# A two-layer graph network kernel: first bias by matmul, one wide eviction, a VectorE low part, and later edge transposes

## The chip, the cores and the metric

The kernel runs on one core of one Trainium2 chip. The metric is the device time of one execution in microseconds (us). The engines are called PE (TensorE), DVE (VectorE), ACT (ScalarE), POOL (GpSimd) and SP (SyncE), as in the profile.

## What is computed

A block of a graph network with a layer norm in front and a residual around it: 100000 nodes of 256 features, 25000 edges sorted by destination, 16 relations, all in float32.

```python
h = jnp.maximum(_layernorm(x, axis=-1), 0.0)
x = x + _L0_gnn_ref(h, edge_index, edge_type_16, W1, root1, bias1, W2, root2, bias2)
# _L0_gnn_ref:
x = jax.nn.relu(rgcn_layer(node_emb, src, dst, edge_type, W1, root1, bias1))
x = rgcn_layer(x, src, dst, edge_type, W2, root2, bias2)
# rgcn_layer:
out0 = x @ root + bias
s = jax.ops.segment_sum(xj * mask[:, None], dst, num_segments=N)      # per relation
cnt = jax.ops.segment_sum(mask, dst, num_segments=N)
h = s / jnp.maximum(cnt, 1.0)[:, None]
out = out + jnp.einsum('nbi,bio->nbo', hb, Wr).reshape(N, d)           # 64 blocks of 4x4
```

## The kernel before, in words

After a setup that makes index tables and splits the weights, there are two passes over groups of 512 nodes and pairs of 128-edge tiles: 196 groups (GROUPS), the first 98 of them (PAIRS) with layer one's edges, the other 98 with layer two's. A third loop of 98 pairs then corrects the rows of nodes that have incoming edges. The span has the three loops at about 160 to 1560, 1560 to 2880 and 2880 to 3466 us.

In a step g of the first two loops (function `step` of each engine), the nodes of a group are handled as if they had no edges: layer norm (`node_stats`, `node_std`, `node_root`, `node_norm`, two groups ahead), transposes to feature-major form (`turn_nodes`, one ahead), layer one (`layer_one`, halves m = 0 and 1 of the output features), relu, layer two (`layer_two`, halves a = 0 and 1 of the rows), residual and store. To keep precision, float32 matrices are split into a high part, rounded by the write, and a low part, the rest. `layer_one` has three terms (root_hi x h_hi, root_lo x h_hi, root_hi x h_lo), and `layer_two` has them too as parts 0, 1 and 2. Low parts: `hT_lo` is made on DVE from PSUM (`low_part`), `o1T_lo` on POOL (`low_parts`, line 672) from `o1T` and `o1T_hi`, which ACT evicts (`save_o1`, line 917) with the bias as a column, one pair for each half.

Beside this the step treats 256 edges. PE expands the relation's blocks from a one-hot matrix (`expand`), DVE multiplies them with the source features (`product`, line 810) and sums (`message`), and PE adds up equal destinations (`aggregate`, with masks `same_dst` and `carried` of `dst_masks`, lines 845 and 846) one step later. ACT evicts these as `sums`, and makes `he` (`edge_norm`, in layer one) and `h_scaled`. In layer one the sources are gathered by POOL (`xe`), normalised, transposed by PE (`eT_done`) into P1[0], evicted as `hTe`, multiplied by root1 into P1[1] (`eP_done`), evicted as `psrc_out` (`psrc_ready`) and stored. In layer two POOL reads a table, gathers rows of the first sums (`sum_in`), and adds them to the stored product (`he`, line 736).

No planner is at work: the order of each engine is the order in which its `step` is written, and engines meet at semaphores (`waits`). `P1` is the PSUM pair psum[1], which layer one, the edge transposes and the source product share. The order of PE in a layer-one step is: layer_one 0; expand 0, aggregate 0; layer_one 1, aggregate 1; edge transposes; turn_nodes; layer_two parts 0 and 1; expand 1; source product; layer_two part 2. The order of ACT is: save_o1 of half 0; sums; he; h_scaled; sums; save_o1 of half 1; nstd; hTe; hT_hi; hn; estd; psrc_out; out1.

Of the kernel before, what the change touches and what calls it, by code (L numbers as in the profile page):

```python
# [24 lines left out]
P = 128  # L25
# [3 lines left out]
def build(nc, x, src, dst, edge_type, w1, root1, bias1, w2, root2, bias2, out):  # L29
# [21 lines left out]
    with ctx:  # L51
# [21 lines left out]
        last_part = sb("last_part", [P, 1])  # L73
        ones = sb("ones", [P, P], BF16)
        relation_of_part = sb("relation_of_part", [P, 1])
# [457 lines left out]
        hn_ready, xT_done, hT_ready = sem("hn_ready"), sem("xT_done"), sem("hT_ready")  # L533
        o1_ready, out1_saved = sem("o1_ready"), sem("out1_saved")
        res1_ready = sem("res1_ready")
# [54 lines left out]
        with nc.Block() as block:  # L590
# [62 lines left out]
            def _(pool):  # L653
# [12 lines left out]

                def low_parts(g):

                    for m in range(K):

                        waits(pool, "pool", (o1_hi_ready, 2 * g + m + 1), (o1_ready, 2 * g + m + 1), (mm2_done, 2 * g))
                        nc.gpsimd.tensor_tensor(o1T_lo[:, m, :, :].rearrange("f q p -> f (q p)"),  # L672
                                                o1T[:, m, :, :].rearrange("f q p -> f (q p)"),
                                                o1T_hi[:, m, :, :].bitcast(F32).rearrange("f q p -> f (q p)"),
                                                op=ALU.subtract).then_inc(o1_lo_ready, 1)

                def residual(g):
# [9 lines left out]
                def step1(g):  # L687
                    if next_edges(g):
                        source_indices(g + 1)

                        waits(pool, "pool", (source_ready, g + 2), (he_ready, g + 1))
                        gather_x()
                    low_parts(g)

                    waits(pool, "pool", (table_scattered, 32 * g))
                    nc.gpsimd.tensor_copy(idx_out[:, :], out_col[:, bass.ds(2 * g, 2)]).then_inc(idx_ready, 1)
                    nc.gpsimd.tensor_copy(idx_edge[:, :], edge_col[:, bass.ds(2 * g, 2)]).then_inc(idx_ready, 1)  # L697
                    waits(pool, "pool", (idx_ready, 2 * g + 2))
# [39 lines left out]
                def step2(g):  # L738
                    ahead = not isinstance(g, int) or g + 1 < GROUPS
                    if ahead:  # L740
                        gather_sum1(g + 1)
                    low_parts(g)
# [19 lines left out]
            def _(dve):  # L762
# [58 lines left out]
                def low_part(n):  # L821


                    waits(dve, "dve", (hT_hi_ready, n + 1), (mm1_done, 2 * n))
                    V.tensor_tensor(hT_lo[:, :, :, :].rearrange("f k q p -> f q k p"),  # L825
                                    psum[0][:, :].rearrange("f (q k p) -> f q k p", q=Q, k=K),
                                    hT_hi[:, :, :, :].bitcast(F32).rearrange("f k q p -> f q k p"),
                                    op=ALU.subtract).then_inc(hT_ready, 1)

                def row(g, tiles, kind):  # L830
# [18 lines left out]
                def step(g, layer):  # L849
# [37 lines left out]
            def _(act):  # L887
# [18 lines left out]
                def save_hT(n):  # L906


                    waits(act, "act", (xT_done, n + 1), (mm1_done, 2 * n))
# [22 lines left out]
                def step(g, layer):  # L932
                    known = isinstance(g, int)
                    save_o1(g, 0)
                    if sums_left(g):
# [9 lines left out]
                    if sums_left(g):  # L945
                        save_sums(g - 1, 1)
                    save_o1(g, 1)
# [10 lines left out]
                    if layer == 1 and next_edges(g):  # L958
                        edge_std(g + 1)
                    if layer == 1:  # L960

# [18 lines left out]
            def _(pe):  # L980
                mm, T = nc.tensor.matmul, nc.tensor.transpose

                def turn_nodes(n):
# [9 lines left out]
                    last.then_inc(xT_done, 1)  # L993

                def layer_one(g, m):
                    terms = [(k, w, h) for w, h in ((root1_hi, hT_hi), (root1_lo, hT_hi), (root1_hi, hT_lo)) for k in range(K)]
                    for n, (k, w, h) in enumerate(terms):
                        last = mm(P1[m][:, :], w[:, k, m * P:(m + 1) * P], h[:, k, :, :].rearrange("f q p -> f (q p)"),  # L998
                                  start=(n == 0), stop=(n == len(terms) - 1))
                    last.then_inc(mm1_done, 1)  # L1000

                def layer_two(g, a, parts):

                    if 0 in parts:

                        waits(pe, "pe", ((res_ready, out1_saved)[a], g))
                        mm(OUT[a][:, :], ones[:, :], bias2_parts[:, :], start=True, stop=False, skip_group_check=True)
                    for part in parts:
# [22 lines left out]
                def step(g, layer):  # L1031
                    known = isinstance(g, int)
                    ahead = not known or g + 1 < GROUPS

                    waits(pe, "pe", (hT_ready, g + 1), (o1_ready, 2 * g - 1),
                          (hTe_ready, g if layer == 1 else PAIRS))
                    layer_one(g, 0)
# [3 lines left out]
                    if sums_left(g):  # L1041
                        aggregate(g - 1, 0)
                    waits(pe, "pe", (o1_ready, 2 * g), (psrc_ready, g if layer == 1 else PAIRS))
                    layer_one(g, 1)
                    if sums_left(g):
                        aggregate(g - 1, 1)
                    if layer == 1:

                        waits(pe, "pe", (he_ready, g + 1), (o1_ready, 2 * g + 1))
                        for u in range(2):  # L1050
                            for k in range(K):
                                last = T(P1[0][:, (u * K + k) * P:(u * K + k + 1) * P], he[:, u, k * P:(k + 1) * P], ident[:, :])
                        last.then_inc(eT_done, 1)
                    if ahead:
                        turn_nodes(g + 1)

                    waits(pe, "pe", (o1_hi_ready, 2 * g + 2))
                    layer_two(g, 0, (0, 1))
                    layer_two(g, 1, (0, 1))
                    waits(pe, "pe", (prod_done, 2 * g + 1))  # L1060
                    expand(g, 1, layer)
                    if layer == 1:
                        waits(pe, "pe", (hTe_ready, g + 1))
                        for u in range(2):
                            o = P1[1][:, u * D:(u + 1) * D]
                            mm(o, ones[:, :], bias1_parts[:, :], start=True, stop=False)
# [3 lines left out]
                    waits(pe, "pe", (o1_lo_ready, 2 * g + 2))  # L1070
                    layer_two(g, 0, (2,))
                    layer_two(g, 1, (2,))
                    if sums_now(g):
# [52 lines left out]
        with nc.Block() as block:  # L1126
# [165 lines left out]
            def _(pe):  # L1292
                mm, T = nc.tensor.matmul, nc.tensor.transpose

                def step(i, r):
# [24 lines left out]
                    if in_list(j, 0):  # L1320

                        waits(pe, "pe", (o3, j + 1), (o_lo3, j + 1), (fin3, j - 1))
                        mm(OUT[h][:, :], ones[:, :], bias2_parts[:, :], start=True, stop=False, skip_group_check=True)
                        for part, (o1, w) in enumerate(((o1T_hi, root2_hi), (o1T_hi, root2_lo), (o1T_lo, root2_hi))):
# [31 lines left out]
```

## Time and profile before

| | us |
|---|---|
| median of 3 runs | 3460.75 |
| lowest to highest | 3452.23 to 3460.78 |
| span of the profiled execution | 3466.0 |

The page gives busy times for each engine, DVE 88%, PE 79%, POOL 65%, ACT 59% of the span. It shows the DMA engines at 0.4 to 0.5 of their time through the first loops and the granted PE clock at nearly full speed throughout. In a timeline row stand the start, the duration, engine and line, the operation, what it writes and reads, and the count of merged instructions (for merged ones the duration is that of all). The bracket tells how long the engine was idle before it, and what released it.

### The profile page before, as it was taken

To read this page: it belongs to the slowest core of one execution; us is meant where nothing else is said; L and a number is where in the kernel's file an instruction comes from. 1 tells how busy PE (TensorE), PEld (TensorE's weight loads), DVE (VectorE), ACT (ScalarE), POOL (GpSimd) and SP (SyncE) were. 2 spreads that over 40 slices of the span, in tenths; PEclk is the share of its full clock that TensorE was granted. 3 is DMA by queue.
4 is the path that set the end of the run, shared out by engine and by line. 5 is a ranking of instruction groups with operands and counts; after the bars stand their busy time and mean duration, and the time that the engine had idled before them with its cause. 6 is when DMAs were issued, how large, how long until landed. Compare 5 with 4: busy or idle time off the path is not lost. (4 is left out here: it accounts for less than half of the span.)

```text
span 3466.0 us, 78922 instructions
## 1 busy us (share of the span) xinstructions
PE 2727.4 (79%) x16136; PEld 2236.2 (65%) x16381; DVE 3041.8 (88%) x6149; ACT 2040.0 (59%) x4215; POOL 2237.0 (65%) x2502
## 2 busy tenths in 40 slices
PE   0488888888888888877777777787787786888886
PEld 0377776677766667766666666666665665777776
DVE  6799999999999999978999999899999995666665
ACT  0366666666666666655555555555555554565564
POOL 7255555555555555556666666666666665888886
PEclk9999999999999999999999999999999998999999
DMA  0344444444444444444555555555555544555554
GB/s 18 105 146 146 145 146 146 146 146 146 145 145 145 145 146 147 147 139 139 161 153 161 152 157 151 152 157 152 159 155 152 161 149 148 182 178 178 181 182 128
DMA packets 298896, 514.61 MB, mean 148 GB/s; under 512 B 44509, under 2 KB 198360, under 8 KB 298865
## 3 DMA queue, kind: packets, MB, share of 16 engines
q1 hardware_dynamic: 248688, 414.45, 38.3%
q0 software_dynamic: 50176, 99.82, 10.6%
q8 instruction: 11, 0.18, 0.0%
q14 instruction: 21, 0.16, 0.0%
HBM read 310.31 MB, written 207.03 MB: 149 GB/s over the span
## 5 line engine op out<-in xcount | busy, mean ns | idle before, releaser
L903 ACT ACTIVATE hn<-x_sb,nnmr,nrstd 128x256 f32 (+1 forms) x784 | 407.2, 590 | 686.3 <-DVE nnmr L796 684.4
L845 DVE TENSOR_SCALAR carried<-rows,dcols,last_part 128x128 f32 (+1 forms) x392 | 707.0, 1804 | 33.4 <-PE banks L1029 16.8
L810 DVE TENSOR_TENSOR prod<-banks,h_scaled 128x1024 f32<-128x1024 f32 x392 | 477.0, 1217 | 85.3 <-issue 47.4
L672 POOL TENSOR_TENSOR o1T_lo<-o1T,o1T_hi 128x512 fp32r<-128x512 f32 x392 | 494.8, 1288 | 11.4 <-ACT o1T L917 8.0
L998 PE MATMUL banks<-hT_hi,root_hi 128*128 128x512 f32 x784 | 305.4, 471 | 219.7 <-DVE hT_lo L825 219.7
L818 DVE TENSOR_REDUCE msg<-prod 128x256 f32<-128x1024 f32 x392 | 467.1, 1192 | 0.2 <-DVE prod L810 0.2
L664 POOL DMA_INDIRECT xe<-in_x,idx_src x196 | 193.2, 986 | 297.0 <-ACT he L929 266.1
L681 POOL TENSOR_TENSOR x_sb<-out,x_sb 128x512 f32 (+1 forms) x196 | 251.3, 1282 | 192.3 <-ACT out L966 190.6
L1012 PE MATMUL banks<-root_hi,o1T_hi 128*128 128x256 f32 x1568 | 327.3, 331 | 12.5 <-issue 1.1
L998 PEld LDWEIGHTS banks<-hT_hi,root_hi 128*128 128x128 f32 x784 | 135.7, 193 | 264.5 <-issue 254.2
L1020 PE MATMUL banks<-w_parts,onehot 128*128 128x512 bf16 x686 | 216.8, 386 | 113.5 <-DVE onehot L839 103.5
L917 ACT ACTIVATE o1T_hi<-banks,bias_col 128x512 fp32r<-128x512 f32 x392 | 267.8, 683 | 61.5 <-PE banks L998 59.7
L992 PE MATMUL banks<-ident,hn 128*128 128x128 f32 x1568 | 231.1, 278 | 80.6 <-ACT sums L923 66.7
L771 DVE BATCH_NORM_STATS2 nbn<-x_sb 128x6 f32 (+1 forms) x784 | 272.3, 405 | 5.2 <-DMA x_sb<-in_x 5.0
L701 POOL DMA_INDIRECT last_edge_of<-idx_edge,idx_out x196 | 197.2, 1006 | 123.4 <-POOL idx_edge L697 87.6
L1012 PE MATMUL banks<-root_hi,o1T_lo 128*128 128x256 f32 x1568 | 244.2, 297 | 37.6 <-POOL o1T_lo L672 37.6
L943 ACT ACTIVATE h_scaled<-he,icols 128x256 f32<-128x256 f32 x392 | 178.0, 501 | 155.8 <-POOL he L736 141.7
L917 ACT ACTIVATE o1T<-banks,bias_col 128x512 f32<-128x512 f32 x392 | 269.4, 687 | 0.0
L719 POOL DMA_INDIRECT idx_sum<-last_edge_of,idx_src x196 | 190.6, 973 | 114.5 <-POOL idx_src L716 78.5
L727 POOL DMA_INDIRECT sum_in<-sum,idx_sum x196 | 188.1, 960 | 110.8 <-POOL he L736 76.1
L1012 PEld LDWEIGHTS banks<-root_hi,o1T_lo 128*128 128x128 f32 x1568 | 206.4, 188 | 80.9 <-issue 73.3
L992 PEld LDWEIGHTS banks<-ident,hn 128*128 128x128 f32 x1568 | 178.4, 142 | 119.9 <-issue 100.9
(178 smaller groups left out, 7440.2 us busy)
## 6 DMA issues: line engine op xcount, KB each, us to landing
x_sb<-in_x SPq DMA_DIRECT2D x196, 512.0 KB, 4.5
out<-x_sb SPq DMA_DIRECT2D x196, 512.0 KB
rows<-edge_rows SPq DMA_DIRECT2D x196, 256.0 KB
sum<-sums SPq DMA_DIRECT2D x196, 256.0 KB
p_src<-psrc_out SPq DMA_DIRECT2D x98, 256.0 KB, 2.2
psrc_in<-p_src SPq DMA_DIRECT2D x98, 256.0 KB
s1d<-sum SPq DMA_DIRECT2D x98, 256.0 KB, 3.0
s2d<-sum SPq DMA_DIRECT2D x98, 256.0 KB
```

What stands on the lines that cost most here:

```text
L672: nc.gpsimd.tensor_tensor(o1T_lo[:, m, :, :].rearrange("f q p -> f (q p)"), o1T[:, m, :, :].rearrange("f q p -> f (q p)"), o1T_hi[:, m, :, ...
L681: nc.gpsimd.tensor_tensor(x_g, out1[:, :], x_g, op=ALU.add).then_inc(res1_ready, 1)
L771: last = V.bn_stats(nbn[:, q, :], x_n[:, q, :])
L810: V.tensor_tensor(prod[:, :].rearrange("p (b o i) -> p b o i", o=DB, i=DB), psum[3][:, :].rearrange("p (b o i) -> p b o i", o=DB, i=DB), h ...
L818: V.tensor_reduce(out=msg[:, u, :], in_=prod[:, :].rearrange("p (n i) -> p n i", i=DB), axis=AX.X, op=ALU.add).then_inc(msg_ready, 1)
L845: V.tensor_scalar(carried[:, u, :], dst_row, dcols[:, u:u + 1], last_part[:, :], ALU.is_equal, ALU.mult)
L903: last = A(hn[:, q, :], x_n[:, q, :], ACT.Relu, scale=nrstd[:, q:q + 1], bias=nnmr[:, q:q + 1])
L917: A(o[:, m, :, :].rearrange("f q p -> f (q p)"), P1[m][:, :], ACT.Relu, bias=bias1_col[:, m:m + 1]).then_inc(ready, 1)
L992: last = T(XT[q // 2][:, at:at + P], hn[:, q, k * P:(k + 1) * P], ident[:, :])
L998: last = mm(P1[m][:, :], w[:, k, m * P:(m + 1) * P], h[:, k, :, :].rearrange("f q p -> f (q p)"), start=(n == 0), stop=(n == len(terms) - 1))
L1012: last = mm(OUT[a][:, (q % 2) * D:(q % 2 + 1) * D], o1[:, k, q, :], w[:, k, :], start=False, stop=(part == 2 and k == K - 1), skip_group_c ...
L1020: last = mm(WX[half][:, :], onehot[:, u, :], w_parts[layer - 1][:, half * 512:half * 512 + 512], start=True, stop=True)
```

## The change

`bias1` comes into layer one as a first matmul of each half (`bias_one`: bias parts against 512 columns of ones), and both halves are signalled by one semaphore. ACT evicts both halves in one pass of 128x1024 with relu, as `o1T_hi` alone. DVE makes `o1T_lo` from PSUM in one instruction (`o1_low_part`: max with 0, then subtract), between `nnmr` and `hT_lo`. POOL's `low_parts` goes. PE makes the edge transposes behind layer_two's parts 0 and 1 and expand 1, then layer_two part 2, then the source product. ACT evicts `hTe` behind `estd` and not ahead of `hT_hi`. The wait for `psrc_ready` moves from the second half of layer one to the head of PE's step.

```diff
-        ones = sb("ones", [P, P], BF16)
+        ones = sb("ones", [P, 2 * D], BF16)
...
-                def low_parts(g):
-                    for m in range(K):
-                        waits(pool, "pool", (o1_hi_ready, 2 * g + m + 1), (o1_ready, 2 * g + m + 1), (mm2_done, 2 * g))
-                        nc.gpsimd.tensor_tensor(o1T_lo[:, m, :, :].rearrange("f q p -> f (q p)"),
...
-                    low_parts(g)
...
+                def o1_low_part(g):
+
+                    waits(dve, "dve", (o1_hi_ready, g + 1), (mm2_done, 2 * g))
+                    V.scalar_tensor_tensor(out=o1T_lo[:, :, :, :].rearrange("f k q p -> f (k q p)"), in0=psum[1][:, :], scalar=0.0,
+                                           in1=o1T_hi[:, :, :, :].bitcast(F32).rearrange("f k q p -> f (k q p)"),
+                                           op0=ALU.max, op1=ALU.subtract).then_inc(o1_lo_ready, 1)
...
                         message(g, 0)
+                    o1_low_part(g)
                     if not known or g + 1 < GROUPS:
                         low_part(g + 1)
...
-                def save_o1(g, m):
-                    waits(act, "act", (mm1_done, 2 * g + m + 1), (mm2_done, 2 * g), (o1_lo_ready, 2 * g))
-                    for o, ready in ((o1T_hi, o1_hi_ready), (o1T, o1_ready)):
-                        A(o[:, m, :, :].rearrange("f q p -> f (q p)"), P1[m][:, :], ACT.Relu,
-                          bias=bias1_col[:, m:m + 1]).then_inc(ready, 1)
+                def save_o1(g):
+                    waits(act, "act", (mm1_done, g + 1), (mm2_done, 2 * g), (o1_lo_ready, g))
+                    A(o1T_hi[:, :, :, :].rearrange("f k q p -> f (k q p)"), psum[1][:, :], ACT.Relu).then_inc(o1_hi_ready, 1)
...
                     if not known or g + 2 < GROUPS:
                         node_std(g + 2)
-                    if layer == 1:
-                        waits(act, "act", (eT_done, g + 1), (eP_done, g))
-                        A(hTe[:, :, :, :].rearrange("f u k p -> f (u k p)"), P1[0][:, :], ACT.Copy).then_inc(hTe_ready, 1)
                     if not known or g + 1 < GROUPS:
                         save_hT(g + 1)
...
                         edge_std(g + 1)
                     if layer == 1:
+                        waits(act, "act", (eT_done, g + 1), (eP_done, g))
+                        A(hTe[:, :, :, :].rearrange("f u k p -> f (u k p)"), P1[0][:, :], ACT.Copy).then_inc(hTe_ready, 1)
...
+                def bias_one(m):
+                    mm(P1[m][:, :], bias1_parts[:, m * P:(m + 1) * P], ones[:, :], start=True, stop=False)
...
-                    waits(pe, "pe", (hT_ready, g + 1), (o1_ready, 2 * g - 1),
-                          (hTe_ready, g if layer == 1 else PAIRS))
+                    waits(pe, "pe", (hT_ready, g + 1), (o1_lo_ready, g), (psrc_ready, g if layer == 1 else PAIRS))
+                    bias_one(0)
+                    bias_one(1)
                     layer_one(g, 0)
...
-                    waits(pe, "pe", (o1_ready, 2 * g), (psrc_ready, g if layer == 1 else PAIRS))
                     layer_one(g, 1)
                     if sums_left(g):
                         aggregate(g - 1, 1)
+                    if ahead:
+                        turn_nodes(g + 1)
+
+                    waits(pe, "pe", (o1_hi_ready, g + 1))
+                    layer_two(g, 0, (0, 1))
+                    layer_two(g, 1, (0, 1))
+                    waits(pe, "pe", (prod_done, 2 * g + 1))
+                    expand(g, 1, layer)
+                    waits(pe, "pe", (o1_lo_ready, g + 1))
                     if layer == 1:
-                        waits(pe, "pe", (he_ready, g + 1), (o1_ready, 2 * g + 1))
+                        waits(pe, "pe", (he_ready, g + 1))
                         for u in range(2):
                             for k in range(K):
                                 last = T(P1[0][:, (u * K + k) * P:(u * K + k + 1) * P], he[:, u, k * P:(k + 1) * P], ident[:, :])
                         last.then_inc(eT_done, 1)
...
+                    layer_two(g, 0, (2,))
+                    layer_two(g, 1, (2,))
                     if layer == 1:
                         waits(pe, "pe", (hTe_ready, g + 1))
```

## Rows read from the trace of the kernel before

**Rows 1.** The page, busy us (share of the span) and instructions of each engine

```profile
PE 2727.4 (79%) x16136; PEld 2236.2 (65%) x16381; DVE 3041.8 (88%) x6149; ACT 2040.0 (59%) x4215; POOL 2237.0 (65%) x2502
```

**Rows 2.** Busy time by stretch, one of each layer; columns as in the head row

```profile
core 0: us, PE busy (x) PEld busy (x) DVE busy (x) ACT busy (x) POOL busy (x), PEclk, DMA share, GB/s
300.00:1500.00 1200.00, 1047.70 (x5929) 841.32 (x6010) 1151.68 (x2418) 815.44 (x1668) 693.52 (x836) 1.00 0.46 146
1700.00:2500.00 800.00, 627.96 (x3379) 491.31 (x3436) 750.28 (x1361) 452.42 (x885) 538.29 (x533) 0.97 0.54 156
```

**Rows 3.** Groups by line and shape, 300 to 1500 us: busy us, mean ns | idle before

```profile
L845 DVE TENSOR_SCALAR carried<-rows,dcols,last_part 128x128 f32 x167 | 309.5, 1853 | 14.7 <-PE banks L1029 14.7
```

**Rows 4.** Timeline of one layer-one step and the start of the next

```profile
800.75 1.21 DVE L810 TENSOR_TENSOR prod<-banks,h_scaled 128x1024 f32<-128x1024 f32 x1
...
801.62 0.97 POOL L664 DMA_INDIRECT xe<-in_x,idx_src  x1 [0.30 <-ACT o1T_hi L917]
...
801.89 3.32 DVE L845 TENSOR_SCALAR carried<-rows,dcols,last_part 128x128 f32 x1
802.02 0.60 ACT L953 ACTIVATE hTe<-banks 128x512 f32<-128x512 f32 x1
...
802.60 2.52 POOL L672 TENSOR_TENSOR o1T_lo<-o1T,o1T_hi 128x512 fp32r<-128x512 f32 x2
...
804.43 0.27 PE L1066 MATMUL banks<-bias_parts,ones 128*128 128x256 bf16 x1
...
805.52 1.03 PE L1068 MATMUL banks<-root_sb,hTe 128*128 128x256 f32 x4
...
806.66 1.21 DVE L825 TENSOR_TENSOR hT_lo<-banks,hT_hi 128x1024 fp32r<-128x1024 f32 x1
807.00 2.08 ACT L903 ACTIVATE hn<-x_sb,nnmr,nrstd 128x256 f32 x4 [3.47 <-DVE nnmr L796]
...
808.12 0.70 PE L998 MATMUL banks<-hT_hi,root_hi 128*128 128x512 f32 x2 [0.63 <-DVE hT_lo L825]
...
808.68 0.25 DVE L786 BATCH_NORM_AGGREGATE emv<-ebn 128x2 f32<-128x6 f32 x2
...
809.07 0.29 ACT L896 ACTIVATE estd<-emv,eps_col 128x2 f32<-128x2 f32 x1
809.12 0.63 PE L998 MATMUL banks<-hT_lo,root_hi 128*128 128x512 f32 x2
809.27 0.58 ACT L963 ACTIVATE psrc_out<-banks 128x512 f32<-128x512 f32 x1
...
810.80 0.59 PE L1020 MATMUL banks<-w_parts,onehot 128*128 128x512 bf16 x2 [1.06 <-DVE onehot L839]
...
811.66 0.59 PE L1029 MATMUL banks<-sums,carried 128*128 128x256 f32 x2
...
812.46 0.38 ACT L923 ACTIVATE sums<-banks 128x256 f32<-128x256 f32 x1 [0.96 <-PE banks L1029]
...
815.11 1.21 DVE L810 TENSOR_TENSOR prod<-banks,h_scaled 128x1024 f32<-128x1024 f32 x1
```

**Rows 5.** Timeline of POOL in one step of layer two

```profile
2208.56 1.29 POOL L736 TENSOR_TENSOR he<-psrc_in,sum_in 128x512 f32<-128x512 f32 x1
...
2211.93 0.95 POOL L727 DMA_INDIRECT sum_in<-sum,idx_sum  x1 [0.30 <-ACT o1T_hi L917]
...
2217.57 0.18 POOL L716 COPY idx_src<-src_col 128x2 int32 x1 [2.16 <-issue]
...
2222.06 1.27 POOL L736 TENSOR_TENSOR he<-psrc_in,sum_in 128x512 f32<-128x512 f32 x1
```

**Rows 6.** Timeline at the first step of layer two

```profile
1565.14 0.95 POOL L727 DMA_INDIRECT sum_in<-sum,idx_sum  x1 [0.30 <-ACT o1T L917]
...
1565.27 0.34 DVE L845 TENSOR_SCALAR carried<-rows,dcols,last_part 128x128 f32<-128x128 f32 x1
1565.53 3.25 DVE L846 SCALAR_TENSOR_TENSOR same_dst<-rows,dcols,upper 128x128 f32<-128x128 f32 x1
```

**Rows 7.** Busy time in a stretch of a layer-two step; columns as in rows 2

```profile
2214.00:2214.90 0.90, 0.90 (x8) 0.55 (x6) 0.90 (x1) 0.00 (x0) 0.90 (x2) 1.00 0.97 177
```

More of the change, by code:

```diff
@@ L533, in build @@
         hn_ready, xT_done, hT_ready = sem("hn_ready"), sem("xT_done"), sem("hT_ready")
-        o1_ready, out1_saved = sem("o1_ready"), sem("out1_saved")
+        out1_saved = sem("out1_saved")
         res1_ready = sem("res1_ready")
@@ L665, in gather_x @@
                                                 in_offset=at(idx_src[:, u:u + 1])).then_inc(xe_gathered, 16)
-                def low_parts(g):
-                    for m in range(K):
-                        waits(pool, "pool", (o1_hi_ready, 2 * g + m + 1), (o1_ready, 2 * g + m + 1), (mm2_done, 2 * g))
-                        nc.gpsimd.tensor_tensor(o1T_lo[:, m, :, :].rearrange("f q p -> f (q p)"),
-                                                o1T[:, m, :, :].rearrange("f q p -> f (q p)"),
-                                                o1T_hi[:, m, :, :].bitcast(F32).rearrange("f q p -> f (q p)"),
-                                                op=ALU.subtract).then_inc(o1_lo_ready, 1)
                 def residual(g):
@@ L741, in step2 @@
                         gather_sum1(g + 1)
-                    low_parts(g)
                     if not isinstance(g, int) or g + 2 < GROUPS:
@@ L821, in low_part @@
                 def low_part(n):
-                    waits(dve, "dve", (hT_hi_ready, n + 1), (mm1_done, 2 * n))
+                    waits(dve, "dve", (hT_hi_ready, n + 1), (mm1_done, n))
                     V.tensor_tensor(hT_lo[:, :, :, :].rearrange("f k q p -> f q k p"),
@@ L906, in save_hT @@
                 def save_hT(n):
-                    waits(act, "act", (xT_done, n + 1), (mm1_done, 2 * n))
+                    waits(act, "act", (xT_done, n + 1), (mm1_done, n))
                     A(hT_hi[:, :, :, :].rearrange("f k q p -> f q k p"),
                       psum[0][:, :].rearrange("f (q k p) -> f q k p", q=Q, k=K), ACT.Copy).then_inc(hT_hi_ready, 1)
-                def save_o1(g, m):
-                    waits(act, "act", (mm1_done, 2 * g + m + 1), (mm2_done, 2 * g), (o1_lo_ready, 2 * g))
-                    for o, ready in ((o1T_hi, o1_hi_ready), (o1T, o1_ready)):
-                        A(o[:, m, :, :].rearrange("f q p -> f (q p)"), P1[m][:, :], ACT.Relu,
-                          bias=bias1_col[:, m:m + 1]).then_inc(ready, 1)
+                def save_o1(g):
+                    waits(act, "act", (mm1_done, g + 1), (mm2_done, 2 * g), (o1_lo_ready, g))
+                    A(o1T_hi[:, :, :, :].rearrange("f k q p -> f (k q p)"), psum[1][:, :], ACT.Relu).then_inc(o1_hi_ready, 1)
                 def save_sums(g, u):
@@ L933, in step @@
                     known = isinstance(g, int)
-                    save_o1(g, 0)
                     if sums_left(g):
@@ L946, in step @@
                         save_sums(g - 1, 1)
-                    save_o1(g, 1)
+                    save_o1(g)
                     if not known or g + 2 < GROUPS:
                         node_std(g + 2)
-                    if layer == 1:
-                        waits(act, "act", (eT_done, g + 1), (eP_done, g))
-                        A(hTe[:, :, :, :].rearrange("f u k p -> f (u k p)"), P1[0][:, :], ACT.Copy).then_inc(hTe_ready, 1)
                     if not known or g + 1 < GROUPS:
@@ L959, in step @@
                         edge_std(g + 1)
+                    if layer == 1:
+                        waits(act, "act", (eT_done, g + 1), (eP_done, g))
+                        A(hTe[:, :, :, :].rearrange("f u k p -> f (u k p)"), P1[0][:, :], ACT.Copy).then_inc(hTe_ready, 1)
                     if layer == 1:
@@ L998, in layer_one @@
                         last = mm(P1[m][:, :], w[:, k, m * P:(m + 1) * P], h[:, k, :, :].rearrange("f q p -> f (q p)"),
-                                  start=(n == 0), stop=(n == len(terms) - 1))
-                    last.then_inc(mm1_done, 1)
+                                  start=False, stop=(n == len(terms) - 1))
+                    if m == 1:
+                        last.then_inc(mm1_done, 1)
                 def layer_two(g, a, parts):
@@ L1006, in layer_two @@
                         waits(pe, "pe", ((res_ready, out1_saved)[a], g))
-                        mm(OUT[a][:, :], ones[:, :], bias2_parts[:, :], start=True, stop=False, skip_group_check=True)
+                        mm(OUT[a][:, :], ones[:, 0:P], bias2_parts[:, :], start=True, stop=False, skip_group_check=True)
                     for part in parts:
@@ L1053, in step @@
                         last.then_inc(eT_done, 1)
[L1054 to L1061, printed above, removed]
+                    layer_two(g, 0, (2,))
+                    layer_two(g, 1, (2,))
                     if layer == 1:
@@ L1065, in step @@
                             o = P1[1][:, u * D:(u + 1) * D]
-                            mm(o, ones[:, :], bias1_parts[:, :], start=True, stop=False)
+                            mm(o, ones[:, 0:P], bias1_parts[:, :], start=True, stop=False)
                             for k in range(K):
@@ L1069, in step @@
                         last.then_inc(eP_done, 1)
-                    waits(pe, "pe", (o1_lo_ready, 2 * g + 2))
-                    layer_two(g, 0, (2,))
-                    layer_two(g, 1, (2,))
                     if sums_now(g):
@@ L1322, in step @@
                         waits(pe, "pe", (o3, j + 1), (o_lo3, j + 1), (fin3, j - 1))
-                        mm(OUT[h][:, :], ones[:, :], bias2_parts[:, :], start=True, stop=False, skip_group_check=True)
+                        mm(OUT[h][:, :], ones[:, 0:P], bias2_parts[:, :], start=True, stop=False, skip_group_check=True)
                         for part, (o1, w) in enumerate(((o1T_hi, root2_hi), (o1T_hi, root2_lo), (o1T_lo, root2_hi))):
```

## The prediction

> **What bounds the kernel now.** I read the page first: of the span of 3466.0 us VectorE (DVE) is busy 88% [rows 1]. The page's chain of waits starts only in the third loop, which the change leaves alone, so I went on to busy time by stretch. In a stretch of layer one DVE is busy 1151.68 of 1200 us; in a stretch of layer two 750.28 of 800, with the DMA engines at 0.54 [rows 2]. The groups by line show what is odd there: `carried` at line 845, a 128x128 operation, averages 1853 ns [rows 3]. In the timeline of one layer-one step [rows 4] it has two lives. The second `carried` of a step starts at 801.89 and ends at 805.21, while GpSimd (POOL) first generates a gather (to 802.59) and then makes the two low parts of line 672 (802.60 to 805.12). It ends 0.09 us after them: it waits for POOL. So the two additions that the change removes cost DVE about 3 us a step. A step lasts 815.11 - 800.75 = 14.36 us.
>
> Layer two is another case. POOL there runs a ring of its own [rows 5]: sum into `he` at 2208.56, gathers of `sum_in`, the second at 2211.93, then nothing to do until `idx_src` at 2217.57 except line 672 inside that gap (2.16 us of it are still idle), then the `idx_sum` gathers, the residual, and `he` again at 2222.06. That is 13.50 us a step, and what fills the gap is the landing of the gather, not line 672.
>
> **The change part by part.**
> The two POOL additions go. On DVE, `carried` is held no longer by line 672. It is an open point whether the gather alone holds it. In the first step of layer two a `carried` of 0.34 us ran inside a gather (1565.27 against 1565.14 to 1566.09), yet the mask behind it was held 3.25 us, to the end of line 672 [rows 6]. In the normal step the gather starts earlier relative to DVE. Bounds: never held, `carried` done at 1.49 us after the start of the product (1.14 us for the product's slot, 0.35); held to the gather's end at 802.59, 1.84 us after the product's start at 800.75 [rows 4]. A third, held also by POOL's two small copies that now follow at once, would be about 0.6 us more (an estimate from a copy's 0.18 us in [rows 5], twice, and a gap). I take 1.84, since `carried` in every normal step starts well inside the gather and never gets out.
> The Trainium skill (SBUF — State Buffer, Who interferes with whom) says that VectorE in a two-port mode and GpSimd take a shared port as a lock for a whole instruction, so that the later one blocks fully. By that rule the value is 1.84; by the row at 1565.27 it would be 1.49, and the total some 34 us lower (0.35 x 96). The rule would also have line 672's successor on DVE free of the lock, as one of its inputs is in PSUM.
>
> The DVE low part is new: 128x1024 from PSUM and SBUF, like `hT_lo`, 1.21 us [rows 4]. Its form (max, then subtract) has no row of this size; bounds 1.13 (spacing in the pipeline) to 1.3; I take 1.15. It stands before `hT_lo` and the edge statistics.
>
> ScalarE (ACT) makes one wide pass in place of four half as wide. ACT is not the bound (815.44 of 1200 us, [rows 2]), so this is worth nothing directly. The two bias matmuls (128x512 bf16, a pair takes 0.59, [rows 4]) cost TensorE (PE) 0.6 us at the head of a step. Today PE has room there: layer one's first half begins at 808.12 and ends at about 809.75, and `onehot` releases it only at 810.80. The larger `ones` is set once: under 1 us, nothing.
>
> **What is moved** matters most. Before, `hTe` was evicted ahead of `hT_hi` (802.02), the source product ran at 804.43 to 806.55, and its eviction at 809.27 was needed only by the second half of layer one. After, ACT evicts `hTe` behind the square root of the edge statistics, PE makes the source product behind that, and PE waits for its eviction (psrc_ready) at the head of the next step, now ahead of both halves, of `expand` and of the aggregation. Behind that waiting instruction are queued everything that leads to the next product: matrix expansion, aggregation, ACT's `sums`, then `he`, `h_scaled`. This closes a ring through four engines. From one product(g,0) to the next, all from [rows 4]:
> 1. product to release of `carried`: 1.84.
> 2. release to the end of the edge statistics, today 805.12 to 808.93 (the row at 808.68 lasts 0.25): 3.81, plus the new low part 1.15: 4.96.
> 3. statistics to `estd` 0.14, to the next ACT operation 0.20, `hTe` 0.60: 0.94. ACT's four `hn` are done by then (they lasted to 809.08 when `nnmr` came 2.6 us later).
> 4. ACT to PE 0.25 (as 807.87 to 808.12), source product 2.12: 2.37.
> 5. PE to ACT 0.21 (812.25 to 812.46), `psrc_out` 0.58, back to PE 0.25: 1.04.
> 6. bias 0.60, first half of layer one 1.55: 2.15.
> 7. expansion to the release of `sums`, 810.80 to 812.46: 1.66.
> 8. `sums` to the product, 812.46 to 815.11: 2.65.
> Sum 1.84 + 4.96 + 0.94 + 2.37 + 1.04 + 2.15 + 1.66 + 2.65 = 17.61 us, against 14.36: 3.25 us more a step. About 96 of layer one's 98 steps have the whole ring: +312 us. Now DVE has slack: its own work would need only 14.36 - (3.32 - 0.79) + 1.15, about 13 us. The 2.5 us freed by POOL lies inside the ring (item 1 is short because of it), and is more than used up.
>
> In layer two the edge operations don't exist, so the ring doesn't close. PE starts at about 6 us after the product, expands at about 8.5, and has all done by 13. POOL's ring decides and stays 13.50. But SP's queue moves: the load of `rows` waits for the second masks, which come 2.5 us earlier, and it and `psrc_in` (256 KB each) then issue inside the landing of the gather, when the DMA engines are already at 0.97 [rows 7]. SP's own earlier transfers fill that time anyway, so I take 0; bounds -0.2 (less traffic later) to +0.6 us a step (half of a 256 KB transfer at some 200 GB/s), that is -19 to +58 us.
> Third loop: unchanged.
>
> Total: 3466.0 + 312 = 3778 us of span. The median before is 3460.75, 5 us under the span; with that, 3773 us.
>
> **The rivals.**
> A, forecast: the ring closes, layer one 17.6 us a step, layer two unchanged. Range of its own: no hold on `carried` -34; ACT and PE answer 0.2 us faster in two places -38; small copies ahead of `carried` +55; edge gather landing late +40. About 3700 to 3860. Chance 0.70.
> B, the ring closes and layer two also slows by the SP loads that move into the gather's landing: 3773 + 58 = 3831, up to 3880 with A's own spread. For it: DMA at 0.97 there. Against it: SP's queue is backed up then in any case. Chance 0.10.
> C, the ring is priced too high: if the modelled ends of matmuls and the waits between engines overlap more than the rows show, 16 us a step, +1.6 x 96 = 157, giving 3618. Chance 0.09.
> D, faster: DVE stays the bound in layer one, because the source product and its eviction come out before the head of the next step. This needs items 1 to 8 to sum to less than 14.36 us; then a step is DVE's 13.0, -1.36 x 96 = -131, giving 3330. For it: DVE is 96% busy, and a held operation of 3.3 us goes. Against it: the eight items follow each other by waits in the code, and 3.2 us would have to be missing. Chance 0.08.
> E, no change: gain of DVE and the ring cancel. It needs a ring of just 14.3 to 14.4 us. Chance 0.03.
>
> **How the numbers follow.** Forecast 3773. The range holds A and B: 3690 to 3880, leaving C, D, E out at 0.20. A measurement of this kernel can tell 0.3%, some 10 us. Faster by more than that: D, 0.08; within: E, 0.03; slower: A, B and C, 0.89.
>
> **What would show each step.** Second `carried` of a step in layer one down from 3.3 us to 0.4 to 0.9 with no POOL addition behind it. The new low part 1.1 to 1.3 us on DVE, `hT_lo` behind it. Largest waits of layer one: DVE's product for ACT's `h_scaled`, 4 us a step, and PE's first matmul of a step for ACT's `psrc_out`. DVE's share in layer one down from 96% to near 75%. In layer two the `he` additions still 13.5 us apart, and POOL idle about 4.7 us before `idx_src` in place of 2.16. The forecast is wrong if `psrc_out` ends less than 8 us after the product, if `hTe` does not wait for `estd`, or if `he` additions in layer two move apart.

## The result, and the profile after

| | before | after |
|---|---|---|
| median | 3457.43 us | 3858.93 us |
| lowest to highest | 3452.23 to 3460.78 | 3849.0 to 3866.22 |
| span of the profiled execution | 3466.0 | 3861.2 |
| ratio, 95% interval | | 1.116 [1.1144, 1.1177] |

The kernel before has one run more here than in the table ahead of the change.

The change makes the kernel 401.5 us slower. The forecast was 3773 us, in a range of 3690 to 3880. It had the direction, the place (layer one) and the ring of waits, and was 86 us short.

The page after, busy us of each engine (compare [rows 1]):

```profile
PE 2935.6 (76%) x16527; PEld 2342.2 (61%) x16773; DVE 2795.8 (72%) x6345; ACT 1775.2 (46%) x3627; POOL 1737.7 (45%) x2110
```

Every engine but PE has less to do, POOL by 500 us, and all wait more. Busy time by stretch, of the kernel after; the columns are PE, PEld, DVE, ACT, POOL, then the granted clock, the DMA share and GB/s (compare [rows 2]):

```profile
300.00:1500.00 1200.00, 921.55 (x4740) 695.67 (x4804) 782.78 (x1948) 550.77 (x1103) 370.54 (x520) 0.92 0.35 113
2100.00:2800.00 700.00, 573.85 (x3055) 452.34 (x3104) 615.35 (x1243) 323.80 (x622) 339.99 (x364) 0.95 0.51 155
```

In layer one DVE falls from 96% to 65% busy: no engine is the bound there any longer, PE at 77% being the busiest. The granted clock was 1.00 in this stretch before and is 0.92 now.

The length of a step in each layer says where the time went. In layer one I take the spacing of the evictions of `psrc_out` between 300 and 1400 us, in layer two that of POOL's sums into `he` between 2200 and 2700 us, first to last over their count:

| us a step | layer one | layer two |
|---|---|---|
| before | 14.37 (77 evictions) | 13.52 (37 sums) |
| after | 18.51 (59) | 13.49 (37) |

4.14 us times 97 is 402 us. All of the loss is in layer one.

**One step of layer one after**, a step at full clock, from the head of one PE step to the head of the next. Timeline (compare [rows 4]):

```profile
1001.35 0.59 PE L989 MATMUL banks<-ones,bias_parts 128*128 128x512 bf16 x2 [1.05 <-ACT psrc_out L956]
...
1003.41 0.38 PE L1017 MATMUL banks<-w_parts,onehot 128*128 128x512 bf16 x1
...
1004.86 0.38 ACT L917 ACTIVATE sums<-banks 128x256 f32<-128x256 f32 x1 [3.27 <-PE banks L1026]
...
1007.05 1.01 POOL L664 DMA_INDIRECT xe<-in_x,idx_src  x1 [3.74 <-ACT he L923]
...
1007.40 1.23 DVE L798 TENSOR_TENSOR prod<-banks,h_scaled 128x1024 f32<-128x1024 f32 x1 [1.84 <-issue]
...
1008.36 0.96 POOL L664 DMA_INDIRECT xe<-in_x,idx_src  x1 [0.30 <-issue]
...
1008.54 0.34 DVE L840 TENSOR_SCALAR carried<-rows,dcols,last_part 128x128 f32 x1
...
1010.32 1.22 DVE L821 SCALAR_TENSOR_TENSOR o1T_lo<-banks,o1T_hi 128x1024 fp32r<-128x1024 f32 x1
...
1011.46 1.22 DVE L813 TENSOR_TENSOR hT_lo<-banks,hT_hi 128x1024 fp32r<-128x1024 f32 x1
...
1013.54 0.75 DVE L770 BATCH_NORM_STATS2 ebn<-xe 128x6 f32<-128x256 f32 x2 [0.87 <-DMA xe<-in_x,idx_src]
1014.44 0.25 DVE L774 BATCH_NORM_AGGREGATE emv<-ebn 128x2 f32<-128x6 f32 x2
...
1014.88 0.30 ACT L892 ACTIVATE estd<-emv,eps_col 128x2 f32<-128x2 f32 x1 [2.13 <-DVE emv L774]
1015.09 0.58 ACT L952 ACTIVATE hTe<-banks 128x512 f32<-128x512 f32 x1
...
1015.81 0.27 PE L1066 MATMUL banks<-bias_parts,ones 128*128 128x256 bf16 x1 [2.36 <-ACT hTe L952]
...
1016.89 1.03 PE L1068 MATMUL banks<-root_sb,hTe 128*128 128x256 f32 x4
...
1018.12 0.60 ACT L956 ACTIVATE psrc_out<-banks 128x512 f32<-128x512 f32 x1 [2.45 <-PE banks L1068]
...
1018.97 0.59 PE L989 MATMUL banks<-ones,bias_parts 128*128 128x512 bf16 x2 [1.05 <-ACT psrc_out L956]
```

This is the ring of the forecast. From `estd` on each bracket names the link before as what ended the wait. PE idles 2.36 us for `hTe` and 1.05 us for `psrc_out`; the aggregation comes so late that ACT waits 3.27 us for it before `sums`. The step took 1018.97 - 1001.35 = 17.62 us.

One link differs from the forecast. The edge statistics (`ebn`) wait 0.87 us for the edge gather to land, and not for DVE's queue, whose `hT_lo` ended at 1012.68. The gather is released by ACT's `he`, so the way is still a ring, but in such a step neither the masks nor the new low part are on it. Between 300 and 1400 us there are 56 such waits in 59 steps, 39.1 us in all.

In layer two the change does what it says, and nothing comes of it. Timeline of POOL after (compare [rows 5]):

```profile
2201.72 1.27 POOL L725 TENSOR_TENSOR he<-psrc_in,sum_in 128x512 f32<-128x512 f32 x1
...
2205.05 0.95 POOL L716 DMA_INDIRECT sum_in<-sum,idx_sum  x1 [0.30 <-issue]
2210.94 0.20 POOL L705 COPY idx_src<-src_col 128x2 int32 x1 [4.93 <-issue]
```

Line 672 is gone, and POOL idles 4.93 us in its place until the gather has landed.

### The profile page after: what moved, and what is told of

Read it like the earlier page. It is cut to its first block and busy times, and to the rows that moved or that the text cites. A ratio compares the mean times of both kernels' runs of the same rounds, so it can differ in the third digit from the quotient of the medians.

```text
span 3861.2 us, 77374 instructions
## 1 busy us (share of the span) xinstructions
PE 2935.6 (76%) x16527; PEld 2342.2 (61%) x16773; DVE 2795.8 (72%) x6345; ACT 1775.2 (46%) x3627; POOL 1737.7 (45%) x2110
## 5 line engine op out<-in xcount | busy, mean ns | idle before, releaser
L840 DVE TENSOR_SCALAR carried<-rows,dcols,last_part 128x128 f32 (+1 forms) x392 | 233.7, 596 | 361.6 <-PE banks L1026 337.6
L917 ACT ACTIVATE sums<-banks 128x256 f32<-128x256 f32 x392 | 146.1, 373 | 651.7 <-PE banks L1026 651.7
L1009 PE MATMUL banks<-root_hi,o1T_hi 128*128 128x256 f32 x1568 | 351.2, 349 | 59.2 <-ACT o1T_hi L912 58.8
L994 PE MATMUL banks<-hT_hi,root_hi 128*128 128x512 f32 x784 | 342.9, 520 | 0.0
L1009 PEld LDWEIGHTS banks<-root_hi,o1T_hi 128*128 128x128 f32 x1568 | 265.8, 207 | 13.8
L1009 PE MATMUL banks<-root_lo,o1T_hi 128*128 128x256 f32 x1568 | 266.9, 295 | 0.0
L994 PE MATMUL banks<-hT_hi,root_lo 128*128 128x512 f32 x784 | 262.9, 418 | 0.0
L994 PE MATMUL banks<-hT_lo,root_hi 128*128 128x512 f32 x784 | 262.5, 418 | 0.0
L821 DVE SCALAR_TENSOR_TENSOR o1T_lo<-banks,o1T_hi 128x1024 fp32r<-128x1024 f32 x196 | 238.7, 1218 | 0.0
L813 DVE TENSOR_TENSOR hT_lo<-banks,hT_hi 128x1024 fp32r<-128x1024 f32 x196 | 238.0, 1214 | 0.4 <-ACT hT_hi L906 0.4
```

What stands on the lines that cost most here:

```text
L821: V.scalar_tensor_tensor(out=o1T_lo[:, :, :, :].rearrange("f k q p -> f (k q p)"), in0=psum[1][:, :], scalar=0.0, in1=o1T_hi[:, :, :, :].b ...
L840: V.tensor_scalar(carried[:, u, :], dst_row, dcols[:, u:u + 1], last_part[:, :], ALU.is_equal, ALU.mult)
L1009: last = mm(OUT[a][:, (q % 2) * D:(q % 2 + 1) * D], o1[:, k, q, :], w[:, k, :], start=False, stop=(part == 2 and k == K - 1), skip_group_c ...
```

## The experiments

Ratios are to the kernel before, timed on the same chip in the same session, with 95% intervals. Steps are measured as above.

**1. The wait for psrc_ready put back** to the second half of layer one, in the changed kernel.

```diff
-                    waits(pe, "pe", (hT_ready, g + 1), (o1_lo_ready, g), (psrc_ready, g if layer == 1 else PAIRS))
+                    waits(pe, "pe", (hT_ready, g + 1), (o1_lo_ready, g))
                     bias_one(0)
-                    bias_one(1)
                     layer_one(g, 0)
...
+                    waits(pe, "pe", (psrc_ready, g if layer == 1 else PAIRS))
+                    bias_one(1)
                     layer_one(g, 1)
```

> The changed kernel, with one thing undone: the wait for psrc_ready, and the second bias matmul with it, stand again ahead of the second half of layer one, not at the head of PE's step. Ring theory: PE still makes the source product before the head of the next step, as its queue is in order, but the way to ACT and back (0.21 + 0.60 + 0.25 us) and one bias matmul (0.3) leave the ring: about 1.35 us a step of layer one, 3859 - 1.35 x 96 = 3730 us. Rival (the new DVE low part and the bias matmuls are what costs): no change, 3859. Layer two as it was.

Measured: 3694.51 us, ratio 1.069 [1.0666, 1.0714]; layer one 16.96 us a step, granted clock 0.94, layer two 13.39. One wait and one bias matmul were worth 1.55 us a step, 0.2 more than expected. The clock, slightly higher than 0.92, may be part of that; it was not tested apart.

**2. hTe evicted ahead of the square root of the edge statistics.**

```diff
+                    if layer == 1:
+                        waits(act, "act", (eT_done, g + 1), (eP_done, g))
+                        A(hTe[:, :, :, :].rearrange("f u k p -> f (u k p)"), P1[0][:, :], ACT.Copy).then_inc(hTe_ready, 1)
                     if layer == 1 and next_edges(g):
                         edge_std(g + 1)
-                    if layer == 1:
-                        waits(act, "act", (eT_done, g + 1), (eP_done, g))
-                        A(hTe[:, :, :, :].rearrange("f u k p -> f (u k p)"), P1[0][:, :], ACT.Copy).then_inc(hTe_ready, 1)
```

> The changed kernel, with ACT's eviction of hTe ahead of the square root of the edge statistics (behind hn). Ring theory: hTe no longer waits for DVE's edge statistics, but for ACT's hn, which ends about 5.35 us after the product, where hTe now begins at 7.69: 2.3 us a step, 3859 - 2.3 x 96 = 3640 us. Rival (new DVE and PE work costs): no change. Rival (the late landing of the edge gather is what sets the ring): the same 2.3 us go, and the clock does not change.

Measured: 3538.96 us, ratio 1.0246 [1.0229, 1.0263]; layer one 15.20 us a step. Timeline of ACT, whose step has its product at 1000.39:

```profile
1003.67 2.08 ACT L899 ACTIVATE hn<-x_sb,nnmr,nrstd 128x256 f32 x4 [1.13 <-DVE nnmr L784]
1005.65 0.58 ACT L950 ACTIVATE hTe<-banks 128x512 f32<-128x512 f32 x1
1007.54 0.30 ACT L892 ACTIVATE estd<-emv,eps_col 128x2 f32<-128x2 f32 x1 [1.31 <-DVE emv L774]
```

`hTe` begins 5.26 us after the product and no longer 7.69. Expected was 2.3 us a step; it was 3.31. Busy time by stretch shows the rest:

```profile
300.00:1500.00 1200.00, 1043.13 (x5846) 801.86 (x5845) 985.85 (x2368) 671.42 (x1343) 452.44 (x632) 1.00 0.42 138
```

The granted clock is 1.00 again. The second rival of the expectation, that the clock would not change, fell. The clock also fits the excess of 1.0 us: the change from 18.51 to the 17.6 us of a step at full clock (experiment 4) is 0.9.

**3. Both.** The two edits above together.

> The changed kernel with both: psrc_ready waited for ahead of the second half, and hTe ahead of estd. Ring theory: the ring is down by 3.65 us to about 14 us, and DVE's own work, about 13.3 us a step, is next. A step of layer one near 14 us: 3440 us, range 3400 to 3480, so faster than the kernel before or equal to it. Rival (new DVE and PE work costs): still near 3860.

Measured: 3413.75 us, ratio 0.9884 [0.9867, 0.99]; layer one 13.89 us a step, clock 1.00. All the rest of the change stays in: the bias matmuls, the wide eviction, the DVE low part, and the later edge transposes and source product. So the 402 us come from the two things undone. Taken together the rest does not cost them, and with it the kernel is 1.2% faster than the kernel before. What each of them is worth alone was not measured. The rival fell.

**4. Fillers.** Where do the 86 us beyond the forecast come from? The changed kernel does more work here.

```diff
                     if layer == 1:
+                        for _ in range(8):
+                            mm(P1[1][:, :], bias1_parts[:, 0:P], ones[:, :], start=True, stop=True)
                         waits(pe, "pe", (hTe_ready, g + 1))
```

> The changed kernel with eight more bf16 matmuls of 128x512 ahead of PE's wait for hTe in layer one. They write into the half of P1 that the source product then starts anew, so they change no result; at full clock they take 1.8 us of the 2.4 us that PE is idle there. It asks where the 86 us beyond the forecast come from. Clock theory: the granted clock in layer one (0.92 after, 1.00 before) rises, a step goes from 18.5 to 17.6 us or so, and the kernel gets faster by 50 to 85 us although it does more. Landing theory (the edge gather's late landing, 0.65 us a step): clock or not, the time stays at 3859 or gets longer.

Measured: 3775.23 us, ratio 1.0928 [1.091, 1.0946]. Eight more matmuls a step make the changed kernel 84 us faster by the medians, 80 by the two ratios. Busy time by stretch, and the fillers and the source product's first matmuls behind them in the timeline:

```profile
300.00:1500.00 1200.00, 1020.03 (x5585) 739.03 (x5584) 821.73 (x2045) 579.23 (x1158) 389.35 (x544) 1.00 0.37 119
```

```profile
1004.66 1.90 PE L1064 MATMUL banks<-ones,bias_parts 128*128 128x512 bf16 x8
...
1006.59 1.03 PE L1070 MATMUL banks<-root_sb,hTe 128*128 128x256 f32 x4
```

The clock is at 1.00 and a step at 17.59 us, where the forecast's sum at full clock had 17.61. The landing theory fell as the cause of the 86 us. The fillers both shorten PE's idle time and raise its busy share (85% for 77%); which of the two brings the clock back was not separated.

**5. POOL's additions made short** in the kernel before, to price line 672 alone. Most of `o1T_lo` stays zero, so part of the low term is left out.

```diff
-                        nc.gpsimd.tensor_tensor(o1T_lo[:, m, :, :].rearrange("f q p -> f (q p)"),
-                                                o1T[:, m, :, :].rearrange("f q p -> f (q p)"),
-                                                o1T_hi[:, m, :, :].bitcast(F32).rearrange("f q p -> f (q p)"),
+                        nc.gpsimd.tensor_tensor(o1T_lo[:, m, 0, 0:8],
+                                                o1T[:, m, 0, 0:8],
+                                                o1T_hi[:, m, 0, 0:8].bitcast(F32),
                                                 op=ALU.subtract).then_inc(o1_lo_ready, 1)
```

> The kernel before, with POOL's two additions of line 672 made on 8 columns in place of 512 (the rest of o1T_lo stays at zero: part of the low term is left out). It measures what line 672 costs by itself. The theory of the port: the second carried of a step falls from 3.3 us to 0.35, layer one loses 1.5 to 2.5 us of its 14.36 us a step (DVE's own work is then 11.5 us, PE's 12.6), and layer two does not change (13.45 us a step), as POOL's ring of gathers sets it: 3457 - 2 x 96 = 3265 us, range 3220 to 3320. Rival (DVE sets layer two as well): layer two falls too, and the total is near 3150.

Measured: 3337.56 us, ratio 0.9671 [0.9655, 0.9687]; layer one 13.20, layer two 13.45 us a step. Groups of `carried` (min, median, max ns), and the waits of DVE in layer one (total us, times, longest):

```profile
L848 DVE TENSOR_SCALAR carried<-rows,dcols,last_part x167: 346/365/399, 304.0 to 1399.3; 128x128 f32 x167
```

```profile
DVE ebn L785 <- DMA xe<-in_x,idx_src: 134.1, 83, 2.2
```

`carried` falls to 0.365 us, as expected, and layer two does not move. But the gain in layer one is 1.17 us a step and not 2: freed of 3 us, DVE arrives at the edge statistics ahead of the gather, and waits 134.1 / 83 = 1.6 us for it. The expectation was 73 us too hopeful; it had no term for that wait.

**6. The moves alone**, in the kernel before: bias, evictions and POOL's low parts as they were.

```diff
-                          (hTe_ready, g if layer == 1 else PAIRS))
+                          (psrc_ready, g if layer == 1 else PAIRS))
                     layer_one(g, 0)
...
-                    waits(pe, "pe", (o1_ready, 2 * g), (psrc_ready, g if layer == 1 else PAIRS))
+                    waits(pe, "pe", (o1_ready, 2 * g))
                     layer_one(g, 1)
```

(and the edge transposes, the source product and `hTe` in the places of the changed kernel)

> The kernel before, with the moves alone: edge transposes behind layer_two's parts 0 and 1, source product behind part 2, hTe behind estd, psrc_ready waited for at the head of PE's step. The bias, the two ACT passes and POOL's low parts stay as before. Ring theory: edge statistics end 8.2 us after the product (as before), then 0.94 + 2.37 + 1.04 + 1.55 + 1.66 + 2.65: 18.4 us a step at full clock, up to 19.3 with the clock of the changed kernel: 3457 + 4.0 x 96 = 3841 to 3457 + 4.9 x 96 = 3927 us. So the moves alone cost as much as the whole change or more. Rival (the slowdown is that of the bias matmuls and the low part): near 3457 us.

Measured: 4001.64 us, ratio 1.1596 [1.1577, 1.1616]; layer one 19.99 us a step, granted clock 0.86:

```profile
300.00:1500.00 1200.00, 901.18 (x4257) 669.57 (x4314) 821.34 (x1736) 598.77 (x1200) 493.43 (x600) 0.86 0.32 105
```

The moves cost 550 us; the other half of the change takes some 145 of them back (143 by the medians, 151 by the ratios). The step is 0.7 us longer than the upper end expected, with a clock lower than the 0.92 which that end assumed. This kernel also settles what holds DVE. Timeline:

```profile
1011.21 0.34 DVE L845 TENSOR_SCALAR carried<-rows,dcols,last_part 128x128 f32 x1
1011.46 3.23 DVE L846 SCALAR_TENSOR_TENSOR same_dst<-rows,dcols,upper 128x128 f32<-128x128 f32 x1
```

```profile
1011.03 0.96 POOL L664 DMA_INDIRECT xe<-in_x,idx_src  x1 [0.31 <-ACT o1T_hi L917]
1011.99 2.53 POOL L672 TENSOR_TENSOR o1T_lo<-o1T,o1T_hi 128x512 fp32r<-128x512 f32 x2
```

`carried` runs inside the gather, and `same_dst` behind it ends at 1014.69, 0.17 us after line 672 (1014.52).

**7. Layer two: the residual moved into POOL's gap**, on top of kernel 3. It asks whether POOL's own sequence sets layer two.

```diff
                     if ahead:
                         gather_sum1(g + 1)
+                    if not isinstance(g, int) or g > PAIRS:
+                        residual(g - 1)
                     if not isinstance(g, int) or g + 2 < GROUPS:
                         read_table(g + 2)
-                    residual(g)
...
+                residual(GROUPS - 1)
```

> The kernel with both undone waits (3414 us), and in layer two POOL's residual of the step before is made while the gather of sum_in lands, not between the idx_sum gathers and the sum into he. Theory of POOL's ring in layer two: its 13.45 us lose the 1.25 us of the residual, and DVE's own work of about 12.3 us is next: 1.1 us a step, 3414 - 1.1 x 97 = 3307 us. Rival: the store of the output now comes later in SP's queue, the loads of psrc_in behind it too, and the sum into he waits for them: no gain, or a loss of up to 1 us a step (3414 to 3510).

Measured: 3666.74 us, ratio 1.0615 [1.0597, 1.0633]; layer two 16.12 us a step. The rival was right in kind and too small: 2.6 us a step, where it had up to 1. Timeline of POOL, then of SP:

```profile
2411.67 1.26 POOL L725 TENSOR_TENSOR he<-psrc_in,sum_in 128x512 f32<-128x512 f32 x1 [6.07 <-DMA psrc_in<-p_src]
```

```profile
2401.49 0.35 SPq L645 DMA_DIRECT2D out<-x_sb  x1
2404.61 0.34 SPq L594 DMA_DIRECT2D x_sb<-in_x  x1
2405.36 0.40 SPq L614 DMA_DIRECT2D sum<-sums  x1
2406.37 0.34 SPq L597 DMA_DIRECT2D rows<-edge_rows  x1
2407.08 0.39 SPq L602 DMA_DIRECT2D psrc_in<-p_src  x1
```

The load of `x` waits until the output just stored has landed (3.1 us), and the load of `psrc_in` stands three transfers behind it.

**8. The load of psrc_in at the head of SP's step**, on top of kernel 7.

```diff
+                    if layer == 2 and (not known or g + 1 < GROUPS):
+                        waits(sp, "sp", (hl1_ready, g - PAIRS + 1))
+                        load_psrc(g + 1 - PAIRS)
                     if not known or g + LOOKAHEAD < GROUPS:
...
-                    if layer == 2 and (not known or g + 1 < GROUPS):
-                        waits(sp, "sp", (hl1_ready, g - PAIRS + 1))
-                        load_psrc(g + 1 - PAIRS)
```

> The kernel with the residual in the gap (3667 us), and SP's load of psrc_in now at the head of its step, ahead of the load of x, which waits for the output's store. In that kernel the sum into he waited 6 us a step for psrc_in (layer two 16.1 us a step). If that wait is all that stood against it, POOL's ring in layer two falls to 13.45 - 1.25 = 12.2 us, with DVE's own work of about 12.3 us beside it: 3414 - 1.1 x 97 = 3307 us, range 3290 to 3350. Rival: the loads of x or of the rows come late in their turn, and layer two stays at 13.5 us or more, 3414 us or more.

Measured: 3314.38 us, ratio 0.9602 [0.9586, 0.9618]; layer two 12.40 us a step, expected 12.2 to 12.3. Busy time by stretch, layer two:

```profile
2200.00:2700.00 500.00, 432.89 (x2430) 331.37 (x2430) 487.38 (x970) 255.62 (x486) 266.97 (x283) 1.00 0.55 170
```

DVE is busy 487.38 of 500 us: POOL's sequence was the bound of layer two, and DVE is next. The earlier load alone would not explain it: in kernel 3 the waits of POOL for `psrc_in` between 2200 and 2700 us are 0.6 us in all. And DVE's time is not all work. Group of `carried` in the same stretch:

```profile
L842 DVE TENSOR_SCALAR carried<-rows,dcols,last_part 128x128 f32 x77 | 63.2, 821 | 6.7 <-issue 6.7
```

It averages 821 ns where it takes 0.35 us unheld, up to 2.10: it now often meets the residual's addition. That is some 0.9 us of a step's 12.40, an estimate from 0.47 us twice a step. This version leaves nothing of the result out and is the fastest of all.

## Why the prediction was right, and where it was short

- **The ring through four engines.** Right but for one link, the edge gather. The step at 1001.35 to 1018.97 took 17.62 us, the sum had 17.61; experiment 4, at full clock throughout, averages 17.59. Experiments 1 and 2 take one link each out of it, 3 takes both, and 6 makes it without the rest of the change.
- **Inside the sum several terms missed, and that they cancelled to 0.01 us is luck.** Item 1, the release of `carried`, was taken at 1.84 us and is 1.48 (1008.54 + 0.34 - 1007.40): the gather does not hold it, so the lower bound and the row at 1565.27 [rows 6] were right, and the choice between the bounds was wrong. Item 2 had 4.96 us to the end of the statistics; it is 5.81 (1014.69 less 1008.88), of which 0.87 is the wait for the edge gather. In the forecast that landing was only a term of the range. The new low part was priced at 1.15; its spacing to `hT_lo` is 1.14. Items 3 to 5 summed to 4.35 and measure 4.28 (1014.69 to 1018.97). Items 6, 7 and 8 were 2.15, 1.66 and 2.65; they measure 2.06 (1001.35 to 1003.41), 1.45 (to 1004.86) and 2.54 (to 1007.40).
- **The clock: the missing 86 us.** The forecast laid the ring out at the clock of the kernel before and gave the waits of PE that the ring makes no price. This is the step that failed. Busy time by step of the changed kernel, start and end of each step in front, the granted clock third from the end:

```profile
982.76:1001.35 18.59, 14.79 (x74) 11.11 (x75) 11.31 (x29) 8.49 (x18) 5.70 (x8) 0.90 0.36 113
1001.35:1018.97 17.62, 13.18 (x74) 10.16 (x76) 12.05 (x31) 8.49 (x18) 5.69 (x8) 1.00 0.37 119
1018.97:1037.75 18.78, 14.24 (x73) 10.71 (x75) 12.98 (x36) 8.48 (x18) 5.70 (x8) 0.91 0.34 112
...
1056.67:1075.88 19.21, 14.53 (x73) 10.86 (x75) 13.05 (x36) 8.49 (x18) 5.71 (x8) 0.91 0.35 109
1075.88:1093.14 17.26, 13.18 (x73) 10.17 (x75) 11.04 (x25) 8.49 (x18) 5.71 (x8) 1.00 0.37 122
1093.14:1109.99 16.85, 13.15 (x73) 10.13 (x75) 12.06 (x31) 8.49 (x18) 5.69 (x8) 1.00 0.39 125
```

  Steps at 1.00 take 16.85 to 17.62 us, steps at 0.90 to 0.91 take 18.59 to 19.21. A clock of 0.9 for a step is a part of it at 1.2 GHz, the rest at 2.4. In the third of these steps it falls between 1034 and 1035 us, as a stretch behind that and PE's timeline show; four matmuls of the source product take 1.91 us there for 1.03 at full clock:

```profile
1035.00:1036.00 1.00, 1.00 (x3) 0.81 (x3) 1.00 (x4) 0.00 (x0) 0.00 (x0) 0.50 0.00 0
```

```profile
1033.52 0.27 PE L1066 MATMUL banks<-bias_parts,ones 128*128 128x256 bf16 x1 [2.50 <-ACT hTe L952]
...
1034.79 1.91 PE L1068 MATMUL banks<-root_sb,hTe 128*128 128x256 f32 x4
```

  Ahead of the fall PE had been idle 2.50 us for `hTe`, a wait that comes once a step, beside the one for `psrc_out`. Part of the slow time lies on the ring: the source product, for whose eviction the next step waits, is in it. Experiment 4 fills the first of these idle times and gets back 80 to 84 of the 86 us. The Trainium skill (TensorE: Matmul & The Clock Gate, HAM oscillation) says that a matmul kernel whose TensorE waits for a DMA after each burst of matmuls falls back to half the clock each time. The waits of its example are longer than the 2.50 us here. The trace agrees in kind, with 0.92 over layer one and 1.00 once the wait is filled.
- **DVE is not the bound any longer.** Right in kind. The forecast had its share near 75%; it is 65%, at a longer step. The waits that it named are there, but neither is its engine's largest. Waits between 300 and 1400 us (total us, times, longest):

```profile
DVE carried L840 <- PE banks L1026: 210.2, 59, 5.1
DVE prod L798 <- issue: 110.0, 60, 1.8
PE banks L1066 <- ACT hTe L952: 128.5, 59, 2.7
```

  The product waits 1.8 us a step and not 4, as DVE waits 3.6 us before it, with `carried`, for the aggregation. PE waits 2.2 us a step for `hTe` and 1.05 for `psrc_out`.
- **Layer two unchanged.** Right: 13.49 against 13.52 us a step, POOL idle 4.93 us where about 4.7 were forecast. SP's load of `rows` did move forward inside the gather's landing, from 7.69 us after the sum into `he` (2216.25 less 2208.56) to 5.31 (2207.03 less 2201.72), and `psrc_in` with it. With steps of the same length, rival B has no price here.
- **The other rivals.** D, faster because DVE stays the bound, needed the source product off the ring; experiment 3 is that case, at 13.89 us a step in place of D's 13.0. So even then the gain is 40 us or so, not 131. Between 300 and 1400 us DVE's product still waits there 0.9 us in 49 of 80 steps, and the edge statistics 0.5 us for the gather in 60. C and E did not come about.

## What to carry to other kernels

Before an operation is moved down an engine's queue, write out who waits for its result in the next step and add up the way back to the same instruction: a wait that was free turns into a loop when its producer comes late and its consumer early. Time freed on the busiest engine is worth only what the next wait leaves, here 1.2 us of 3 (experiment 5), and nothing where another engine's own sequence sets the step, as in layer two. A sum that comes out right is to be compared term by term: here the total was met by terms that missed both ways. And a stall of TensorE is to be priced twice, once as the wait and once as the clock that it costs the matmuls behind it.

## What the runs showed of the hardware that was not expected

A gather's issue on POOL (`DMA_INDIRECT`) does not hold DVE: a 128x128 `tensor_scalar` took 0.34 us inside one (1008.54 in a gather from 1008.36 to 1009.32), and so did a mask with two inputs in SBUF right behind it (1008.79, of the same kernel after):

```profile
1008.79 0.34 DVE L841 SCALAR_TENSOR_TENSOR same_dst<-rows,dcols,upper 128x128 f32<-128x128 f32 x1
```

All 119 `carried` and 119 `same_dst` between 300 and 1400 us of that kernel took 0.34 to 0.35 us. With a two-input addition of POOL queued behind the gather, the same kinds of instruction are held to about its end, 3.32 us in [rows 4] and 3.23 in experiment 6. The hold begins ahead of the addition's recorded start: `carried` of [rows 4] would have ended at 802.23, 0.37 us before it. Where in between POOL takes hold was not measured, since POOL's recorded starts are rough. By the rule of a lock for a whole instruction that the forecast leaned on (the Trainium skill, SBUF — State Buffer, Who interferes with whom) the gather should have blocked `carried`; the measurement decides against it for gathers, and for it with additions.

TensorE's clock can make more work faster: eight matmuls added to each of 98 steps took 80 to 84 us off.
